# A GRU with a mixture-of-experts FFN in its gaps: last chunk through all experts, Silu, paired routing, wider halves, big loads on another queue

## What was changed

The last chunk of 128 tokens is no longer sorted. `BOUND` ends at 15, where the last 16 of now 37 blocks are listed; chunk 16 (index 15) goes through all eight experts in order as units 64 to 71 of the shared expert's pipeline (`s_unit` with u >= NU: 48 matmuls of 128 columns, then 6 of 512), the weights loaded from SP's queue into the place of `W_hh` and of the gates' buffers (`x_weights`, after step 256), and the sum kept in SBUF (`acc_init`, `x_acc`) and stored once (`y_store`). Tanh and two products become one Silu and one product. Chunks are routed two at a time (`GROUPS`). The halves are split 1024 columns an instruction. The bound over the weights is taken in two turns, so that the shared expert's weights are split before the others are scanned, and unit 0 no longer waits for the gates. `scan_load`, `ew_load`, `ew_store`, `rows_init` and `y_init` go to POOL's queue. `list_` has fewer operations in five parts. Costs and budgets of the plan are new.

```diff
-BOUND = (6, 8, 10, 12, 14, 15, 16)
+BOUND = (6, 8, 10, 12, 14, 15)
...
+GROUPS = [(2 * g, 2 * g + 1) for g in range(NBLK - 1)] + [(NCH - 2,), (NCH - 1,)]
...
-    LOOP = {"PE": 2.1, "DVE": 1.15, "ACT": 1.75, "SP": 99.0, "POOL": 3.0}
-    TAIL = {"PE": 1.3, "DVE": 1.3, "ACT": 1.5, "SP": 99.0, "POOL": 2.0}
-    KEPT = {"PE": 0.5, "DVE": 0.4, "ACT": 0.5, "SP": 0.0, "POOL": 2.0}
+    LOOP = {"PE": 2.35, "DVE": 1.25, "ACT": 1.75, "SP": 99.0, "POOL": 3.0}
+    TAIL = {"PE": 1.4, "DVE": 1.4, "ACT": 1.5, "SP": 99.0, "POOL": 2.0}
+    KEPT = {"PE": 0.35, "DVE": 0.3, "ACT": 0.3, "SP": 0.0, "POOL": 2.0}
...
-        p.add("PE", ("gates", n, 0), 0.65, x + ([("gates_out", n - 2)] if n > 13 else []), due=due)
-        p.add("PE", ("gates", n, 1), 0.65, [("gates", n, 0)], due=due)
...
+            p.add("PE", ("gates", n, c), 0.37, before, due=due)
...
-        p.add("SP", ("scan_load", j), 0, seen, step=2, due=2 + 4 * j)
+        p.add("POOL", ("scan_load", j), 1.0, seen, step=2, due=2 + 4 * j)
...
+        p.add("ACT", ("sw_high", k), 1.17, [("floors", 0)] + ([("sw_low", k - 1)] if k not in (0, 8) else []), due=14 + 3 * k)
+        p.add("DVE", ("sw_low", k), 1.25, [("sw_high", k)], due=14 + 3 * k)
...
-                    before += [("gates_out", 95)] if u == 0 else []
-                    before += [("sw_low", 15), ("sw_low", 23)] if b == 0 else []
...
+                before += [("sw_low", 11), ("scales", 0)] if b == 0 else []
+                before += [("x_weights", u - NU)] if u >= NU else []
+            p.add("PE", ("s_unit", u, i), 0.37 if u < NU else 0.46, before, step=s, due=due)
...
+            p.add("DVE", ("x_acc", v), 0.8, [("s_down", u, 0), ("comb", FILED), ("acc_init", 0)], due=due + 4)
+            p.add("SP", ("x_weights", v), 0, [("s_down", u - 3, 0)] if v > 2 else [("ew_store", 7)], step=T, due=T + v)
...
-            p.add("PE", ("up", k, c), 0.64, before, due=due)
+            p.add("PE", ("up", k, c), 0.7, before, due=due)
...
+            def x_weights(v):
+                if v == 0:
+                    e.wait_ge(step_mm, T)
+                    e.wait_ge(g_w, T)
...
+                load(view(xwt[v % 3], 12 * 512, F16), ew_d[P * v:P * (v + 1), :], ld_xw[v % 3])
...
-            for k in range(2):
-                x_low(1, k)
+            x_low(1)
...
-            def s_up1_(u):
...
-                e.scalar_tensor_tensor(out=x_, in0=x_, scalar=A_SH, in1=psU[u % 2][:, 256:256 + N],
-                                       op0=ALU.mult, op1=ALU.mult).then_inc(s_up2, 1)
+                e.scalar_tensor_tensor(out=x_, in0=x_, scalar=col(C_UP[u // NU]), in1=psU[u % 2][:, 256:256 + N],
+                                       op0=ALU.mult, op1=ALU.mult).then_inc(s_up, 1)
...
+            def x_acc(v):
...
+                e.scalar_tensor_tensor(out=so[1], in0=psD[v % 2][:, 0:512], scalar=cw[:, v:v + 1], in1=so[1],
+                                       op0=ALU.mult, op1=ALU.add).then_inc(x_sum_, 1)
...
-                e.activation(X[u % 3], psU[u % 2][:, 0:N], ACT.Tanh, scale=reg_tg).then_inc(s_gate, 1)
+                e.activation(X[u % 3], psU[u % 2][:, 0:N], ACT.Silu, scale=reg_tg[u // NU]).then_inc(s_gate, 1)
...
-                e.activation(Xe[k % 2], psS[:, 0:256], ACT.Tanh, scale=reg_tg).then_inc(e_gate, 1)
+                e.activation(Xe[k % 2], psS[:, 0:256], ACT.Silu, scale=reg_tg[1]).then_inc(e_gate, 1)
...
+            def ew_store(n):
+                e.wait_ge(ew_lo, 3 * (n + 1))
+                e.dma_start(ew_d[P * n:P * (n + 1), :], view(R[n % 2], 12 * 512, F16)).then_inc(st_we[n % 2], 16)
...
+            def rows_init():
+                e.dma_start(row_d[:, :], rowinit).then_inc(st_rows, 16)
+                e.dma_start(hid_d[:, :], hpad).then_inc(st_rows, 16)
```

More of the change, by code:

```diff
@@ L78 @@
     LANDS = {"gates_store": 2.0, "gates_load": 6.0, "x_load": 4.0, "scan_load": 11.0, "ew_load": 8.0, "ew_store": 6.0,
-             "rows_init": 20.0, "y_init": 20.0, "tokens_store": 4.0, "file": 6.0, "rows": 5.0, "hidden": 6.0, "weights": 9.0,
+             "rows_init": 25.0, "y_init": 25.0, "x_rows": 6.0, "x_weights": 8.0, "tokens_store": 4.0, "file": 6.0, "rows": 5.0, "hidden": 6.0, "weights": 9.0,
              "add": 6.0, "s_add": 6.0}
@@ L165, in make_plan @@
[L165 to L174, removed]
+        p.add("ACT", ("d_sum", k), 1.25, [("scan_load", k // 4 + 3)] if k >= 4 else [], step=1, due=2 + 2 * k)
@@ new lines, in make_plan @@
+    for w in range(2):
+        scan = [("gu_max", 7), ("d_sum", 3)] if w == 0 else [("gu_max", 23), ("d_sum", 11), ("scales", 0)]
+        due = 9 if w == 0 else 28
+        p.add("DVE", ("bound", w), 0.5, scan, step=7, due=due)
+        p.add("PE", ("bound_in", w), 0.1, [("bound", w)], due=due, takes=True)
+        p.add("DVE", ("bound_max", w), 0.3, [("bound_in", w)], due=due)
+        p.add("PE", ("bound_out", w), 0.1, [("bound_max", w)], due=due)
+        p.add("DVE", ("floors", w), 1.1, [("bound_out", w)], due=due, frees=True)
+        p.add("DVE", ("scales", w), 1.2, [("floors", w)], due=due)
@@ L182, in make_plan @@
[L182 to L186, removed]
+        p.add("POOL", ("ew_load", e), 1.0, free + [("floors", 1)], due=26 + 6 * e)
+        for i in range(3):
+            p.add("ACT", ("ew_high", e, i), 1.17, [("ew_load", e)] + ([("ew_low", e, 0)] if i == 2 else []), due=28 + 6 * e)
+            p.add("DVE", ("ew_low", e, i), 1.25, [("ew_high", e, i)], due=28 + 6 * e)
@@ L187, in make_plan @@
+        p.add("POOL", ("ew_store", e), 1.0, [("ew_low", e, 2)], due=28 + 6 * e)
+    p.add("POOL", ("rows_init", 0), 1.0, [], step=10, due=10)
+    p.add("POOL", ("y_init", 0), 1.0, [], step=24, due=24)
+    for q in range(NCH - 1):
         s = 16 * (q + 1)
-        last = [("rank", q - 1)] if q else []
-        listed = [("list", BOUND.index(q), 2)] if q in BOUND else []
-        p.add("PE", ("tokens", q), 0.55, [("tokens", q - 1)] if q else [], step=s, due=s - 2, takes=True)
+        p.add("PE", ("tokens", q), 0.6, [("tokens", q - 1)] if q else [], step=s, due=s - 2, takes=True)
@@ L230, in make_plan @@
         if k == FIRST_BLOCK[i]:
[L231 to L235, removed]
@@ L241, in make_plan @@
-        p.add("POOL", ("weights", k), 1.0, [("list", i, 2), ("ew_store", 7), ("gates", 95, 1)] + ago(4, "down", 1), due=due - 3)
-        p.add("PE", ("turn", k), 0.55, [("hidden", k)] + chain("turn"), due=due, takes=True)
+        p.add("POOL", ("hidden", k), 1.0, [("rows_out", i), ("tokens_store", BOUND[i] - 1)] + ago(2, "turn"), due=due)
+        p.add("POOL", ("weights", k), 1.0, [("list", i, 3), ("ew_store", 7), ("gates", 95, 3)] + ago(4, "down", 1), due=due - 3)
+        p.add("PE", ("turn", k), 0.6, [("hidden", k)] + chain("turn"), due=due, takes=True)
@@ L769, in _ @@
             for n in range(4):
-                gates(n, 0)
-                gates(n, 1)
+                for c in range(KC):
+                    gates(n, c)
             spread_cross(2, PHH, 4)
```

783 lines of the change are left out of this document (449 added, 334 removed).

## What the kernel has to compute

```python
def cell(h, x):                                   # GRU, 256 steps, B=8, D=512
    gi = x @ W_ih + b_ih;  gh = h @ W_hh + b_hh
    r = sigmoid(i_r + h_r);  z = sigmoid(i_z + h_z)
    n = tanh(i_n + r * h_n)
    h_new = (1.0 - z) * n + z * h
# FFN on the 2048 states of the scan, H=512, 8 experts of width 256, top 2, one shared expert of width 1024
probs = softmax(x @ w_gate);  topk_w, topk_ids = top_k(probs, 2);  topk_w /= sum(topk_w)
act = silu(g) * u                                 # g, u = x @ w_gate_up of every expert
routed = einsum('te,eth->th', combine, act @ w_down)
shared = silu_and_mul(x @ w_sh_gate_up) @ w_sh_down
out = x_in + routed + shared
```

## The kernel as it stood

| | us |
|---|---|
| median of 3 runs (lowest, highest) | 1346.01 (1344.26, 1482.77) |
| the profiled execution, its own time | 1345.93 |
| its span, first to last instruction | 1344.1 |
| PE, DVE, ACT, POOL busy in the span | 1044.0, 898.2, 580.7, 200.7 |
| mean granted TensorE clock | 0.942 |

### Profiler output for the unedited kernel

One profiled execution on the slowest core, in us unless ns is written; L12 is line 12 of the kernel. 1 busy time (PEld: TensorE's weight loads), 2 busy tenths in 40 slices (PEclk: granted clock), 3 DMA queues, 4 the chain that ended last, 5 costly groups with the idle time before them and its releaser, 6 DMA issues.

```text
span 1344.1 us, 34401 instructions
## 1 busy us (share of the span) xinstructions
PE 1044.0 (78%) x12816; PEld 611.9 (46%) x12816; DVE 898.2 (67%) x4017; ACT 580.7 (43%) x1894; POOL 200.7 (15%) x176
## 2 busy tenths in 40 slices
PE   3669887778787867768988897998789788778772
PEld 2446564445544433335554454544455444444331
DVE  6868786777787777776777776778677777422110
ACT  5734355554444443433543443344344334424431
POOL 0000000000000000022112213112210311234442
PEclk9999999889999888889998999999999899989987
DMA  8673952311332432316135415322611443377883
GB/s 316 254 271 97 316 165 105 129 51 60 123 127 95 123 114 113 109 25 228 44 93 166 111 26 169 116 44 34 247 33 34 107 146 109 58 243 208 277 267 46
DMA packets 62728, 181.45 MB, mean 135 GB/s; under 512 B 7018, under 2 KB 39569, under 8 KB 53329
## 3 DMA queue, kind: packets, MB, share of 16 engines
q0 software_dynamic: 17904, 86.07, 23.0%
q1 hardware_dynamic: 44656, 93.19, 19.7%
HBM read 136.99 MB, written 51.28 MB: 140 GB/s over the span
## 4 chain that ended last, share of the span: by engine, by line
PE 45%; DVE 30%; issue 8%; ACT 7%; DMA 7%; another core or an unknown queue 2%; POOL 0%; DVEq 0%; POOLq 0%; ACTq 0%; SPq 0%
PE psG L645 14%; PE psG L651 12%; PE psU L699 7%; DVE arena L956 4%; DVE arena L954 4%; DVE arena L960 4%; PE psS L741 3%; ACT arena L1316 3%; DVE arena L963 3%; DVE arena L965 3%; DVE arena L977 3%; DVE arena L973 3%; DMA y<-arena 2%; DMA gi_scratch<-arena 2%; PE psD L712 2%
## 5 line engine op out<-in xcount | busy, mean ns | idle before, releaser
L645 PE MATMUL psG<-arena 128*32 128x384 f16 x4096 | 224.8, 342 | 187.2 <-DVE arena L977 168.4
L651 PE MATMUL psG<-arena 128*32 128x384 f16 x4096 | 229.2, 346 | 0.8 <-issue 0.8
L645 PEld LDWEIGHTS psG<-arena 128*32 128x32 f16 x4096 | 88.1, 98 | 298.0 <-DVE arena L977 235.4
L954 DVE STREAM_TRANSPOSE arena<-psG 128x128 f32<-128x128 f32 x256 | 81.0, 316 | 186.2 <-PE psG L651 154.9
L1312 ACT ACTIVATE arena<-arena 128x32 f32<-128x32 f32 x256 | 58.5, 228 | 326.8 <-DVE arena L958 321.8
L699 PE MATMUL psU<-arena 128*128 128x256 f16 x1536 | 196.9, 282 | 3.3 <-issue 1.8
L699 PEld LDWEIGHTS psU<-arena 128*128 128x128 f16 x1536 | 150.3, 101 | 47.8 <-issue 18.0
L651 PEld LDWEIGHTS psG<-arena 128*32 128x32 f16 x4096 | 114.9, 101 | 67.6 <-issue 10.9
L1459 POOL DMA_INDIRECT y<-arena x55 | 87.4, 1589 | 351.3 <-ACT arena L1404 211.1
L741 PE MATMUL psS<-arena 128*128 128x512 f16 x468 | 117.6, 390 | 10.5 <-ACT arena L1381 4.8
L1453 POOL DMA_INDIRECT expert_rows<-arena x32 | 31.5, 984 | 566.0 <-DVE arena L1071 560.2
(11 more groups left out here) (147 smaller groups left out, 1506.7 us busy)
## 6 DMA issues: line engine op xcount, KB each, us to landing
expert_weights<-arena SPq DMA_DIRECT2D x8, 1536.0 KB, 6.5
gi_scratch<-arena SPq DMA_DIRECT2D x84, 128.0 KB, 1.9
arena<-gi_scratch SPq DMA_DIRECT2D x14, 768.0 KB
arena<-wgu SPq DMA_DIRECT2D x5, 2048.0 KB, 8.8
arena<-wgu SPq DMA_DIRECT2D x8, 1024.0 KB
arena<-wd SPq DMA_DIRECT2D x3, 2048.0 KB, 10.0
hidden_rows<-hpad SPq DMA_DIRECT2D x1, 4352.0 KB, 17.4
y<-xt SPq DMA_DIRECT2D x1, 4352.0 KB, 16.7
```

Source lines behind the costliest of these rows:

```text
L645: e.matmul(psG[32 * j:32 * j + 32, 0:384], prev[:, c, 2:6].rearrange("p q n -> p (q n)"), whv[c][1][:, :, :, 32 * j:32 * j + 32], start=(c ...
L651: r = e.matmul(psG[32 * j:32 * j + 32, 0:384], prev[:, c, 0:4].rearrange("p q n -> p (q n)"), whv[c][0][:, :, :, 32 * j:32 * j + 32], star ...
L954: e.transpose(Tt[:, 0:4, 0:32], psG[:, 0:128].rearrange("p (f m) -> p f m", m=32)).then_inc(tr_r, 1)
```

## Timing with the edit

Run time went down by 2.9%.

| | before | after |
|---|---|---|
| median, us | 1345.1 | 1305.2 |
| ratio of the medians, 95% interval | | 0.971 [0.966, 0.977] |
| span of the profiled execution, us | 1344.1 | 1304.3 |
| first to last of the step's first transpose (L954, now L1016) | 1098.4 | 1076.1 |
| from the last of these to the end | 194.8 | 177.0 |

A forecast was written before the change was run, and what follows sets the result against it. A chain of steps bounds the loop, 104 of 1098 us lost, followed by a 192 us tail. Loop -11 -15 -8 +3 +1 = -30 and tail -29 take 1344.1 to 1285, with 1.8 around it 1287 us; own range 1255 to 1312.

The forecast's parts named there:

- rival A: Loop gains nothing: stores still wait, wide halves cost 9 us, PE stays cold; 1317 us, chance 0.13.
- B: Tail gains nothing: more PE work and 8 more loads meet full DMA engines; 1316 us, chance 0.14.
- Queue, -11: Loop: big loads on POOL's queue leave gates' stores only engines to share, saving 11 of ACT's 14 us wait.
- Unit 0 and a lighter DVE, -15 by the clock: Loop: earlier shared-expert work and fewer DVE products bring PE work forward, recovering 15 of 29 us lost to lower clock.
- Budgets, -8: Loop: new PE step budgets fit its 2.4 us gap, recovering 8 of 41 us of work overrunning gaps.
- Wide halves +3: Loop, DVE: 1024-column pieces of 1212 to 1492 ns overrun the 1.27 us gap in 42 places, costing 3 us.
- Silu's table +1: ACT: if Silu's table also has Tanh, one more table load, 1.3 us.
- rival C: Silu's table lacks Tanh, so 78 units and blocks need two loads each, 200 us: 1487 us, chance 0.04.
- Routing by pairs and the shorter list: Loop: off the chain while DVE has its gap; counted at nothing, bounds 0 and a gain of 8 us.
- Stalls after lists, 0: Loop: stalls after POOL sends four weight gathers, counted at 20 us, stay; six lists before and after.
- Tail, -29: After the last step: 141 us of PE work at busy share 41.5/45, plus start and end, 163 us against 192.

The follow-up runs named there:

- e8: The changed kernel with the step's old budgets (PE 2.1, DVE 1.15, more kept over): 1331.4 us, 0.988 of before; loop 1074.0, tail 206.9 us.
- e11: The changed kernel with a second 256-column product on DVE per unit and block, booked at old cost: 1347.1 us, 1.004 of before; loop 1076.9, tail 210.6.
- all five: Traces of the changed kernel and of four runs of it with edits only in the tail: loop 1070.2 to 1076.1 us.

## Afterwards

### Why the prediction was right, and where it was not

*Direction and range:* right; 1305 lies in the range of 1240 to 1330 and in the forecast's own, and no rival of the slower side came near. But it lies nearer to rivals A and B (1317 and 1316) than to the forecast's 1287, and that the loop came so near, 22 us for 30, is in part luck: 11 of the 30 were nothing, and PE's late starts, by another step than the one named, gave more than was put on them. None of the runs brings the loop back to 1098, so what shortened it is argued from its pieces and not shown; that the packing of the loop shortens the tail is shown by e8 and e11. The terms, one by one:

- *Queue, -11:* wrong, it is nothing. The step that failed is "in another queue it has only to share the engines", as if sharing cost little. The waits after it are 12.8 us for 13.6, and undoing the move costs nothing. The moved commands that stand behind `rows_init` did no harm: the long steps are 7 and 23, and none is at 16. The rule of the Trainium skill (DMA: Bandwidth & Descriptors, "Issuing engines are not separate DMA queues"), by which another issuer saves only the time to issue, agrees with these rows; for this term rival A was right.
- *Unit 0 and a lighter DVE, -15 by the clock:* the size is near (29 to 17 us in the trace of after, 17 to 22 in all five), the step is wrong. Unit 0 did not move, and moved by hand it brought nothing: the clock falls where the work is then missing. The lighter DVE has a part at most: with the second product back the lower clock takes 25 us, in one trace.
- *Budgets, -8:* mis-sized and misplaced. Late starts fell by 18 us where 8 were taken, but with the old budgets they are as low; by elimination the smaller pieces, booked at their true time, do it, which no run tried alone. What the budgets bring, 26 us, they bring in the tail.
- *Wide halves +3, Silu's table +1:* the load is one of 1283 ns, as taken. A half takes 1278 ns, inside the forecast; over the gap of 1.27 that is 0.01 us, so by the prediction's own working the 42 pieces cost 0.3 us and not 3. The one load answers rival C. The Trainium skill (ScalarE: Activation LUTs, "Table sets: the hidden batching unit") leaves Silu's set open; here one load after the first serves Tanh and Silu up to the end. That the product which Silu saves, with its booking, is worth as much as the whole gain (42 us by e11) was nowhere in the sum: I gave DVE's 32 us in the loop a part of 15 in the clock. Routing by pairs and the shorter list, counted at nothing, were not tried alone.
- *Stalls after lists, 0:* right, they stayed (24.1 us in 7 before over 51 to 1130, 23.4 in 9 after, as waits with no engine named). After the change all nine come behind runs of four or more indirect DMAs, and 19 of the 23 us were to be had by setting these apart.
- *Tail, -29:* PE's work was right at 144 for 141, its cover wrong. The step that failed is "at the busy share of the tail's best stretch": 0.92 was taken, and 144 of 175 is 0.82. I compared DMA and PE as two separate limits (150 and 163) and took the larger; the tail takes 177 with PE busy for 144 and the DMA engines for some 132 of full work, so the waits of the one add to the other. The 16 blocks taken for the tail are 14 by their beginnings and 17 by their ends, which is why PE's sum holds.

### What to carry to other kernels

In a program that fills the gaps of a chain by a plan, price an edit by how much work it lets the gaps take and so takes out of the tail: 0.42 us of DVE for each unit and block, in the kernel and in the plan, were worth 42 us here (35 in the profiled executions), and the loop's length did not show it. Look at the bytes ahead of a small store, not at its queue. Set indirect DMAs on GpSimd a few steps apart when other engines run a chain, two to four in this case.

### What was not expected of the hardware

Four or five indirect DMAs of GpSimd in a row, each about 1 us to issue, are followed in nine of 12 places by a stop of DVE for 1.2 to 4.7 us, and at step 53 by one of PE in the middle of a product for 2.7. There DVE's stop begins 4.7 us after the last of them has been issued, with 0.28 MB moved by the DMA engines in the 13 us around it. Apart by two to four steps, DVE's unnamed waits fall from 23.4 to 4.7 us. No run tells what the two engines wait for.
